# A sandwich layer on eight cores: first-norm tiles issued by SyncE with statistics one tile ahead, eight banks in the gate, two last rows added by GpSimd

### What is the reference?

```python
# x (4, 4096, 2048) f32; norm without gain or bias outside the attention part
def attn(x):
    q, v = x @ Wq, x @ Wv                      # 16 heads of 128
    lam = sigmoid(beta)                        # one decay per head
    states = scan(new = lam * prev + v_t)      # over the 4096 tokens
    y = layernorm(q * states) * ln_g + ln_b
    return (y * silu(x @ Wg)) @ Wo
def ffn(x):
    h = silu(x @ w_gate) * (x @ w_up)          # 8192 wide
    h = keep the 2 largest of each 4 by absolute value
    return h @ w_down
x = x + layernorm(attn(layernorm(x)))
x = x + layernorm(ffn(layernorm(x)))
```

### What does the change do?

SyncE now issues all tiles of x, and GpSimd waits for half of the first tile before it issues the four pieces of the first Wq unit, and for the fourth normalised tile before the next unit. VectorE takes the statistics of tile i+1 before it normalises tile i; ScalarE takes the root before it evacuates the transposed tile, and the logarithm of the decay moves behind the tiles. The gate's groups from 8 on take turns through all eight banks. In the last chunk ScalarE takes the statistics of two rows instead of three (VectorE those of the third), and these two rows are not added by an adding DMA: their residual is loaded early, GpSimd adds it in four pieces per row, and SyncE stores the row.

```diff
+def g_bank(i):
+    return i % 4 if i < 8 else (i - 4) % 8
-FIRST_SCALE = ((2, 3), (3, 1), (4, 2))
+FIRST_SCALE = ((2, 1), (3, 2))
...
     def sync_program(s):
+        s.dma_start(out=xin[0][:, 0], in_=xin_src(0)[:, 0]).then_inc(sem("xin_half_in"), 16)
+        s.dma_start(out=xin[0][:, 1], in_=xin_src(0)[:, 1]).then_inc(xin_sem(0), 16)
+        s.dma_start(out=xin[1], in_=xin_src(1)).then_inc(xin_sem(1), 16)
...
-        for i in range(FIRST, 2 * NT):
-            s.wait_ge(sem("xn_ready"), NT if i in (16, 17) else i - 2 if i < NT else i - 1)
+        s.dma_start(out=xin[2], in_=xin_src(2)).then_inc(xin_sem(2), 16)
+        for i in range(3, 2 * NT):
+            s.wait_ge(sem("xn_ready"), i - 2 if i <= NT else i - 1)
             s.dma_start(out=xin[xin_slot(i)], in_=xin_src(i)).then_inc(xin_sem(i), 16)
...
+        s.wait_ge(sem("f_full"), 64 * LAST + 32)
+        for k in range(2):
+            s.dma_start(out=first_x2[:, k, :], in_=y_d[(8 + k) * 128:(9 + k) * 128, :]).then_inc(first_in[k], 16)
...
+        for k in range(2):
+            s.wait_ge(sem("first_added"), 4 * (k + 1))
+            s.dma_start(out=y_d[(8 + k) * 128:(9 + k) * 128, :], in_=acc[:, k, :]).then_inc(first_out[k], 16)
...
     def gpsimd_program(g):
-        load_x(2)
-        load_head(0)
-        load_head(1)
-        load_x(3)
-        load_head(2)
-        load_x(4)
-        load_head(3)
-        load_x(5)
-        load_x(6)
-        load_x(7)
+        g.wait_ge(sem("xin_half_in"), 16)
+        for hl in range(4):
+            load_head(hl)
         for u in range(1, 16):
-            if u == 2:
+            if u == 1:
+                g.wait_ge(sem("xn_ready"), 4)
+            elif u == 2:
                 g.wait_ge(sem("xn_ready"), 12)
...
+        def add_here(k, pieces):
+            for n in pieces:
+                cols = slice(512 * n, 512 * (n + 1))
+                g.tensor_tensor(acc[:, k, cols], acc[:, k, cols], first_x2[:, k, cols],
+                                ALU.add).then_inc(sem("first_added"), 1)
...
-        add_rows(1)
+        g.wait_ge(sem("y_ready"), 9)
+        g.wait_ge(first_in[0], 16)
+        add_here(0, range(4))
+        add_row(1, 2, 10)
+        g.wait_ge(sem("y_ready"), 11)
+        g.wait_ge(first_in[1], 16)
+        add_here(1, (0, 1))
+        add_row(1, 3, 12)
+        add_here(1, (2, 3))
+        for tl in range(4, 7):
+            add_row(1, tl, 8 + tl + 1)
...
     def vector_program(v):
+        x_stats(0)
+        for i in range(2 * NT):
+            if 1 <= i < 2 * NT - 1:
+                x_stats(i + 1)
+            x_norm(i)
+            if i == 0:
+                x_stats(1)
...
     def scalar_program(a):
         for k in range(8):
+            root()
             evac_x(k)
-            root()
...
-            a.activation(quad[:, i % 4, :], ps[:, i % 4, :], AF.Silu).then_inc(sem("g_silu"), 1)
+            a.activation(quad[:, i % 4, :], ps[:, g_bank(i), :], AF.Silu).then_inc(sem("g_silu"), 1)
...
     def tensor_program(p):
             if i < 4:
                 p.wait_ge(sem("scan_done"), NG - 3 + i)
+            elif i < 8:
+                p.wait_ge(sem("g_silu"), i - 3)
+            elif i < 12:
+                p.wait_ge(sem("mean_ready"), NB)
+                p.wait_ge(sem("yvar_ready"), NB)
             else:
-                p.wait_ge(sem("g_silu"), i - 3)
+                p.wait_ge(sem("g_silu"), i - 7)
```

More of the change, by code:

```diff
@@ L149, in build @@
     shift2 = sb("shift2", [128, NT], F32)
-    sum3, sq3, minus, sd3, rstd3, shift3 = [sb(name, [128, 3], F32) for name in (
-        "sum3", "sq3", "minus", "sd3", "rstd3", "shift3")]
+    sum_a, sq_a, minus_a, sd_a, rstd_a, shift_a = [sb(name, [128, 2], F32) for name in (
+        "sum_a", "sq_a", "minus_a", "sd_a", "rstd_a", "shift_a")]
     c_eps = sb("c_eps", [128, 1], F32)
@@ L169, in build @@
     mn = mm_reg[:, 1024:2048].rearrange("p (j t) -> p j t", j=2)
-    terms = big2[:][:, 0:2 * D].bitcast(F32)
+    first_x2 = big2[:][:, 0:4 * D].bitcast(F32).rearrange("p (k t) -> p k t", k=2)
+    terms = big2[:][:, 4 * D:5 * D]
     hT = big2[:][:, 12 * D:16 * D].rearrange("p (i t) -> p i t", i=8)
@@ L208, in build @@
     xin_in = [sem(f"xin{i}_in") for i in range(3)]
-    xin_first = [sem(f"xin{i}_first_in") for i in range(3)]
     xres_in = [sem(f"xres{i}_in") for i in range(3)]
@@ L213, in build @@
     x3_in = [sem(f"x3_{i}_in") for i in range(2)]
+    first_in = [sem(f"first{i}_in") for i in range(2)]
+    first_out = [sem(f"first{i}_out") for i in range(2)]
     y_out = [sem(f"y{i}_out") for i in range(8)]
     def xin_slot(i):
-        return i % 3 if i < NT else i % 2
-    FIRST = 8
+        return i % 3 if i < NT else (i + 1) % 2
     def xin_sem(i):
-        return xin_first[xin_slot(i)] if i < FIRST else xin_in[xin_slot(i)]
+        return xin_in[xin_slot(i)]
     def xin_landed(i):
-        return 16 * sum(1 for k in range(0 if i < FIRST else FIRST, i + 1) if xin_slot(k) == xin_slot(i))
+        return 16 * sum(1 for k in range(i + 1) if xin_slot(k) == xin_slot(i))
     def xin_src(i):
@@ L314, in sync_program @@
             s.dma_start(out=fm[:, tl, :, :].rearrange("p h q -> p (h q)"), in_=s_x3[tl]).then_inc(x3_in[tl // 4], 16)
+        for b in range(4):
+            s.wait_ge(x2_out[b], X2_ALL[b])
+        s.wait_ge(sem("f_full"), 64 * LAST + 32)
+        for k in range(2):
+            s.dma_start(out=first_x2[:, k, :], in_=y_d[(8 + k) * 128:(9 + k) * 128, :]).then_inc(first_in[k], 16)
         s.wait_ge(x2_out[o_row(NT - 1)], x2_stored(NT - 1))
@@ L323, in sync_program @@
         for tl in range(8):
-            s.wait_ge(y_out[tl], 32 if tl < 7 else 16)
+            s.wait_ge(y_out[tl], 32 if 2 <= tl < 7 else 16)
+        s.wait_ge(first_out[0], 16)
+        s.wait_ge(first_out[1], 16)
         s.wait_ge(sem("last_out"), 64)
@@ L332, in load_unit @@
                             in_=src[:, q * PIECE:(q + 1) * PIECE]).then_inc(w_in[s][q], 16)
[L334 to L341, removed]
         def load_head(hl):
@@ L345, in load_head @@
                         in_=wq_d[0][:, hl * PIECE:(hl + 1) * PIECE]).then_inc(w_in[0][hl], 16)
-        load_x(0)
-        load_x(1)
         iota_f = two[:, 0, 0:128]
@@ L378, in gpsimd_program, with add_row @@
             load_unit(attn_slot(u), (wq_d, wv_d, wg_d, wo_d)[u // 4][u % 4])
+        def add_row(half, tl, ready):
+            g.wait_ge(sem("y_ready"), ready)
+            n = 8 * half + tl
+            g.dma_start(out=y_d[n * 128:(n + 1) * 128, :], in_=acc[:, tl, :],
+                        accum_op=ALU.add).then_inc(y_out[tl], 16)
+        def add_here(k, pieces):
[3 more added lines that the diff above has]
+                                ALU.add).then_inc(sem("first_added"), 1)
         def add_rows(half):
@@ L383, in add_rows @@
                 g.wait_ge(x2_out[b], X2_ALL[b])
[L384 to L388, removed]
+            for tl in range(8):
+                add_row(half, tl, 8 * half + tl + 1)
         for f in range(2 * NCH * 6):
@@ L456, in vector_program, with x_stats @@
         v.tensor_single_scalar(ident[:], two[:, 0, 0:128], c_zero[:, 0:1], ALU.is_equal).then_inc(sem("ident_ready"), 1)
-        v.wait_ge(sem("lam_ln"), 1)
-        v.tensor_scalar_max(loglam[:], loglam[:], c_n87[:, 0:1]).then_inc(sem("lam_clamped"), 1)
-        for i in range(2 * NT):
+        def x_stats(i):
             row = xin[xin_slot(i)]
-            par = lns[0] % 2
-            def landed(n):
+            for n in range(4):
                 if i == 0 and n == 0:
@@ L469, in landed, with x_norm @@
                     v.wait_ge(xin_sem(i), xin_landed(i))
-            stats([row[:, n // 2, n % 2, :] for n in range(4)], landed)
+                done(v.bn_stats(stats6[i % 2][:, 6 * n:6 * n + 6], row[:, n // 2, n % 2, :]))
+            aggregate()
+        def x_norm(i):
+            v.wait_ge(sem("sd_ready"), i + 1)
+            done(v.reciprocal(rstd[i % 2][:], sd[i % 2][:]))
+            settle()
+            v.wait_ge(sem("mv_ready"), i + 1)
             if i < NT:
@@ L478, in vector_program @@
                 v.wait_ge(sem("xb_mm"), i - NT - 1)
-            v.tensor_scalar(xn[xn_slot(i)], row, mv[par][:, 0:1], rstd[par][:],
+            v.tensor_scalar(xn[xn_slot(i)], xin[xin_slot(i)], mv[i % 2][:, 0:1], rstd[i % 2][:],
                             ALU.subtract, ALU.mult).then_inc(sem("xn_ready"), 1)
+        x_stats(0)
[5 more added lines that the diff above has]
+                x_stats(1)
+            if i == NT + 1:
+                v.wait_ge(sem("lam_ln"), 1)
+                v.tensor_scalar_max(loglam[:], loglam[:], c_n87[:, 0:1]).then_inc(sem("lam_clamped"), 1)
         v.wait_ge(sem("xn_ready"), 2 * NT)
@@ L583, in last_scale @@
             par = (lns[0] - 1) % 2
-            if t >= 2 and t not in (11, 12):
+            if t >= 2 and t not in (10, 11):
                 v.wait_ge(sem("y_ready"), t - 1)
@@ L594, in first_scale @@
             v.wait_ge(sem("first_sd"), k + 1)
```

(63 more changed lines are left out.)

### Where does the old version spend its time?

How to read it: one execution, slowest core, us unless ns; L and a number is a source line. 1 busy time by engine, 2 the same in 40 slices (tenths; PEclk the granted TensorE clock), 3 DMA queues, 4 the chain that set the end, 5 groups by cost and what they waited for, 6 DMA issues and landing times.

```text
span 3668.1 us, 45292 instructions; the slowest of 8 cores (3652.2 to 3668.1 us)
## 1 busy us (share of the span) xinstructions
PE 3598.4 (98%) x17808; PEld 1672.5 (46%) x17808; DVE 1776.2 (48%) x2268; ACT 571.1 (16%) x769; POOL 256.2 (7%) x478
## 2 busy tenths in 40 slices
PE   6999999999999999999999999999999999999997
PEld 5444444444444444444444444444444444444443
DVE  5356978647644435343444435543433434343435
ACT  3311121123310101101010101201010101101013
POOL 1000000000000000000000000100000000000000
PEclk8999999999999999999999999999999999999998
DMA  8563131366754544525454536935455535535345
GB/s 205 127 174 47 24 47 24 47 140 178 206 95 71 92 65 74 92 46 92 69 84 78 91 60 134 163 59 92 63 85 83 84 62 85 83 56 92 57 82 103
DMA packets 81103, 331.16 MB, mean 90 GB/s; under 512 B 9216, under 2 KB 9216, under 8 KB 71424
## 3 DMA queue, kind: packets, MB, share of 16 engines
q0 software_dynamic: 68224, 259.03, 43.9%
q1 hardware_dynamic: 12672, 69.24, 5.8%
HBM read 525.36 MB, written 37.75 MB: 154 GB/s over the span
## 4 chain that ended last, share of the span: by engine, by line
PE 94%; DMA 2%; DVE 2%; ACT 1%; issue 1%; POOL 0%; DVEq 0%; ACTq 0%; SPq 0%; POOLq 0%
PE ps L1071 48%; PE ps L1085 23%; PE ps L887 11%; PE ps L1030 5%; PE ps L898 5%; DMA big<-x 1%; PE ps L923 1%; PE ps L872 1%; DMA ring<-Wq 0%; DVE w L543 0%; DMA w<-x 0%; DVE stats L425 0%; DVE big L653 0%; DVE big L566 0%; ACT big L711 0%
## 5 line engine op out<-in xcount | busy, mean ns | idle before, releaser
L1071 PE MATMUL ps<-big,ring 128*128 128x512 bf16 x6016 | 1304.7, 379 | 0.0
L1071 PEld LDWEIGHTS ps<-big,ring 128*128 128x128 bf16 x6016 | 588.6, 98 | 709.9
L1085 PE MATMUL ps<-ring,big 128*128 128x512 bf16 x3072 | 706.1, 379 | 0.0
L615 DVE TENSOR_TENSOR big<-ps,work 128x512 f32<-128x512 f32 x256 | 177.1, 692 | 1011.6 <-PE ps L1071 1009.7
L1085 PEld LDWEIGHTS ps<-ring,big 128*128 128x128 bf16 x3072 | 300.6, 98 | 362.5
L887 PE MATMUL ps<-big,ring 128*128 128x512 bf16 x2048 | 443.2, 379 | 1.9 <-ACT work L774 1.9
L653 DVE TENSOR_TENSOR big<-big,ps 128x512 f32<-128x512 f32 x448 | 296.3, 683 | 272.7 <-PE ps L1085 272.7
L1071 PE MATMUL ps<-big,w 128*128 128x512 bf16 x1920 | 419.3, 379 | 0.0
L831 ACT ACTIVATE work<-ps 128x512 f32<-128x512 f32 x256 | 142.2, 598 | 1361.9 <-PE ps L1071 1033.1
L887 PEld LDWEIGHTS ps<-big,ring 128*128 128x128 bf16 x2048 | 199.9, 98 | 243.6 <-issue 3.8
L1071 PEld LDWEIGHTS ps<-big,w 128*128 128x128 bf16 x1920 | 187.9, 98 | 226.5
(11 more groups left out here) (123 smaller groups left out, 1821.6 us busy)
## 6 DMA issues: line engine op xcount, KB each, us to landing
ring<-w_gate POOLq DMA_DIRECT2D x124, 512.0 KB, 12.5
ring<-w_down POOLq DMA_DIRECT2D x96, 512.0 KB, 12.4
ring<-w_up POOLq DMA_DIRECT2D x64, 512.0 KB, 16.9
w<-w_up POOLq DMA_DIRECT2D x60, 512.0 KB, 18.7
big<-x SPq DMA_DIRECT2D x19, 1024.0 KB, 9.1
w<-xprev SPq DMA_DIRECT2D x16, 1024.0 KB, 6.5
y<-big SPq DMA_DIRECT2D x16, 1024.0 KB, 5.6
w<-w_down POOLq DMA_DIRECT2D x32, 512.0 KB, 12.9
```

Source lines behind the costliest of these rows:

```text
L615: v.tensor_tensor(h_f[:, j, :], ps[:, ffn_bank(k0 + 4 + j), :], quad[:, j, :], ALU.mult).then_inc(sem("h_ready"), 1)
L1071: ins = p.matmul(ps[:, ffn_bank(k), :], w[:, kc, j, :], fm[:, 4 * tb:4 * tb + 4, kc, :], start=(kc == 0), stop=(kc == KC - 1))
L1085: ins = p.matmul(ps[:, ffn_bank(k), :], hT[:, i, 128 * tl:128 * (tl + 1)], w[:, i % 4, 512 * n:512 * (n + 1)], start=(i == 0), stop=(i == 7))
```

### How long did it take before?

| what | value |
|---|---|
| time, median of 3 (lowest to highest) | 3671.93 us (3667.84 to 4140.45) |
| profiled execution: its own time | 3669.66 us |
| span of the slowest core (all: 3652.2 to 3668.1) | 3668.1 us |
| PE busy | 3598.4 us (98%) |
| DVE busy | 1776.2 us (48%) |
| ACT busy | 571.1 us (16%) |
| chain that ended last | PE 94%, DMA 2%, DVE 2%, ACT 1%, issue 1% |
| 1 MB loads of x by SyncE: median us to landing | 9.1 (x19) |
| 1 MB loads of xprev by SyncE: median us to landing | 6.5 (x16) |

### Faster or slower?

Change in run time: +0.96%.

The changed kernel takes 3705.7 us (median; lowest 3704.1) where the kernel before took 3671.93 (lowest 3667.84): a ratio of 1.0096, 95% interval 1.0067 to 1.0125. It is about 35 us slower. The forecast was 3655 us. Some executions of every kernel here were slower, with the cores of one die or of both at a lower granted clock (3907.7 us for the changed kernel); the medians include them, which moves none of them by more than 2.2 us, and the ratios are those of the other executions. Span of the profiled execution 3705.1 us, PE busy 3611.0 us (97%).

A forecast was written before the change was run, and what follows sets the result against it. TensorE was taken to bound nearly the whole kernel, with gains only where it starves: 3671.9 - 8 (opening) - 2 (gate) - 7 (tail) = 3655 us, range 3639 to 3669.

The forecast's parts named there:

- the opening: Stage before TensorE runs without gaps: first tiles and Wq pieces sent sooner, last transposition 8 us earlier, between -6 and +16.
- the gate: Gate stage: VectorE's reciprocals hold ScalarE up, but TensorE idles only 1.94 us there, so 2 us at most gained.
- the tail: Behind the last matmul: two rows become plain stores instead of adding ones, 2 x 3.4 = 6.8 us, taken as 7 us.
- TensorE runs without gaps only from 117.21 us: Whole kernel: TensorE bounds it, so the change wins only in the opening, one gate wait and the tail.
- formula for the tile period: Tile feed, three buffers: (landing + 2.47 + 1.35 + 0.5)/2, 5.4 us at 6.5 us landing, 8 to 11 behind weight bursts.
- The strongest way to be wrong: Tile feed: weight bursts each stall the shortened look-ahead by 12 to 18 us, tile 15 some 20 us later, 3683 us.

### Why was the prediction wrong, and where it was right?

The kernel was forecast at 3655 us, 17 us faster than before, and took 3705.7, about 35 us slower. The main cause of the slowdown is the statistics taken one tile ahead over too few buffers. Put into the kernel before alone, they raised it from 3668.9 to 3716.2 us; taken out of the changed kernel alone, they lowered it from 3705.7 to 3653.4 us, below the kernel before (ratio 0.9941, interval 0.9898 to 0.9984). Taken out of the loop over the xprev tiles alone (the second sixteen tiles, for the scan's carry), they left 3664.4 us, the same time as the kernel before within the interval, with SyncE's issues and ScalarE's new order all in place; so these are not what cost the time. The other parts together gain: with them and without the look-ahead the opening, the gate and the tail are all shorter than before (109.94 against 117.21, 283.15 against 285.25, 73.6 against 82.65 us).

- "TensorE runs without gaps only from 117.21 us", so the change could count only before that, in the gate and in the tail. This is the step that failed: it put the query projections behind 117.21 us, with the xprev tiles in them, at nothing. It read this stretch as out of reach because TensorE was 100% busy there (176.00 of 176.00 us). But sixteen xprev tiles pass through VectorE in that stretch, over two buffers, each needed by TensorE after every two projections: 6.92 + 0.39 = 7.3 us. Before, a load overlapped the other tile's statistics (one issued at 177.01 us, the statistics running from 176.85 to 179.32), and VectorE waited 28.5 us in all for these loads, none of it felt by TensorE. With the statistics ahead no load overlaps any: 4.9 (load) + 2.48 (statistics) + 1.36 (normalisation) and some 0.8 of small steps between make 9.5 us, more than 7.3. With only half of each xprev tile loaded, a load of 3.3 us, the period fell to 8.0 and the kernel to 3687.1 us (one execution). The stretch grew by 41.0 us: TensorE idled 28.6 and took 12.4 more for the same matmuls, at a granted clock of 0.94 instead of 1.00. But for some 3 us, the lower clock adds nothing of its own: from 184 to 320 us what held the kernel up was always a load or VectorE, never TensorE. The prediction had a formula for the tile period with three buffers, (landing + 2.47 + 1.35 + 0.5)/2, and did not work it out for two, where nothing halves it: 4.9 + 4.3 = 9.2 us.
- The opening was to end 8 us sooner; it ended 9.8 us later. The 8 us were one figure for the whole opening, look-ahead included. With the look-ahead removed it ended 7.3 us sooner, so that near agreement is with a different sum; the look-ahead itself cost 17.0 us (109.94 against 126.98; 16.0 in the mean of the eight cores). The formula showed a period that grows with the landing, but the size came out far too small where landings were long: tile 2's load took 17.07 us beside the first weights, so tile 1, which now waits for tile 2, was normalised at 25.06 us where it is at 17.44 without look-ahead, and a load behind the second weight unit took 16.25 us. And it left out that tile 15, whose own statistics were done at 117.1 and which had only tile 14's normalisation ahead of it, to 118.7, was normalised at 123.95 only because the loop takes tile 16's statistics first, and tile 16 is the first xprev tile, landing at 120.8. With the look-ahead kept among the x tiles and removed from there on, tile 15 came 5.9 us sooner (118.04), and the opening ended at 121.44 (118.9 in the mean of the eight cores, against 124.1).
- The strongest way to be wrong was given as the look-ahead stalling behind weight bursts, which puts tile 15 some 20 us later and the kernel at 3683 us. The part of the change was the right one, the place was only half right. Tile 15 came 9.4 us later (123.95 against 114.55). The larger loss was in the xprev tiles: in the changed kernel twelve xprev tiles in a row, each load waiting for the work on the tile before it, took 132 us, where TensorE's rate asks for 12 x 7.3 = 88. Of these 44 us, 12 x (9.5 - 7.3) = 26 come from the undisturbed period and 18 from four loads that took 6.7 to 13.5 us instead of 4.9 beside weight pieces. This split is worked out from the trace and was not tested by a run.
- The gate was to give 2 us at most. It gave 2.1 (283.16 against 285.25 us); the kernel without look-ahead has 283.15 too, and the kernel before with the look-ahead alone still has 285.25 and the wait of 1.9 us.
- The tail was to give 7 us from two rows that are stored plainly instead of by the adding DMA. It gave 9.4, of which about 1 can be scatter. The adding DMA was priced at 6.4 us per MB from a stretch with seven such transfers; with five it ran at 0.509 x 60 / 5.24 = 5.8. Why it was cheaper was not tested.

The Trainium skill, page "DMA: Bandwidth & Descriptors", section "Rules for kernel authors", says that spreading DMAs over several issuing engines gains no bandwidth, since they all run on the same 16 DMA engines and interleave. The trace agrees that they share: a tile issued by SyncE at 53.00 us, while the four weight pieces that GpSimd issued from 41.81 us on were under way (their median was 19.1 us to landing), took 16.25 us to land, and undisturbed xprev tiles took 4.9.

What stays open: 2.2 us in the output projection, whose matmuls and evacuations were not changed. Its length (750.29 to 1012.72 us in the kernel before, 262.4 us) was 259.5 to 262.4 in all the kernels run, so it is taken for scatter. The forecast's 7 us for the tail and the 2 us for the gate were of the right kind, but small beside the 50.8 us that the two tile stretches lost.

### What carries over to other kernels?

Taking work on item i+1 before the step that frees item i's buffer uses up one buffer. Before doing it, count for every loop that shares the code: with one buffer fewer, the load must still fit beside the work on the other tiles. With two buffers one is left, and load and work take turns: the load moves whole into the period. And a stretch in which the engine that sets the time is 100% busy is not out of a change's reach: compare the new period of its feeders with the rate at which it takes from them (here 9.5 against 7.3 us), and watch the tile at which one loop's data runs into the next.

### What did the runs show of the hardware?

GpSimd's additions held up single small operations of VectorE. Timeline of the tail of the changed kernel (start us, us, engine line what), first four additions on GpSimd with an addition of two [128, 1] operands on VectorE within them, then the same beside a pair of GpSimd's additions, and last the same operation without GpSimd at work:

```profile
3656.12 4.96 POOL L394 TENSOR_TENSOR big<-big 128x512 f32<-128x512 f32 x4 [76.86 <-ACT big L863]
...
3659.32 0.55 DVE L628 TENSOR_TENSOR shift<-shift 128x1 f32<-128x1 f32 x1
3659.80 0.67 DVE L692 TENSOR_TENSOR big<-big,ps 128x512 f32<-128x512 f32 x1
...
3665.10 2.49 POOL L394 TENSOR_TENSOR big<-big 128x512 f32<-128x512 f32 x2 [0.74 <-ACT big L863]
...
3666.73 0.88 DVE L628 TENSOR_TENSOR shift<-shift 128x1 f32<-128x1 f32 x1
...
3673.96 0.16 DVE L628 TENSOR_TENSOR shift<-shift 128x1 f32<-128x1 f32 x1
```

It takes 0.16 us alone, and 0.55 and 0.88 beside GpSimd. It ends at 3659.87 and 3667.61, where GpSimd's third addition (3656.12 + 3 x 1.24 = 3659.84) and the end of its pair (3667.59) lie. VectorE's addition from PSUM, of one SBUF operand, starts at 3659.80, runs beside GpSimd's fourth addition and keeps its 0.67 us. The Trainium skill, page "SBUF — State Buffer", section "SBUF: two separate sides", calls the port pair that VectorE and GpSimd share an exclusive lock, held for a whole instruction, which a VectorE operation with two SBUF inputs needs. This trace agrees, with the ends above. Whether these 1.1 us lengthened the tail was not tested.
